# The last 16 input channels and the bias of two layers as 17 fp32 rows instead of six slots of bf16 parts

## The diff under test

In the first and third layer (`split(L)` is false) the last 16 channels and the bias are 17 rows of fp32. `WqkvR` and `W1R` hold these rows twice, at row 0 and at row 32, so that two products can stand in two row groups of the array. They are shared by both layers and reloaded for the third. The second layer keeps the bf16 parts, and only its five cuts of weights are left.

```diff
-    CUTS = [(0, None), (0, 0), (1, None), (1, 0), (1, 1), (1, 2), (1, 3), (2, None), (2, 0)]
-    CUT_AT = {(0, 2): 2, (0, 4): 3, (1, 2): 4, (1, 5): 5, (2, 2): 6, (2, 5): 7, (3, 2): 8}
+    CUTS = [None, 0, 1, 2, 3]
+    CUT_AT = {(0, 4): 0, (1, 2): 1, (2, 2): 2, (3, 2): 3, (4, 2): 4}
+    PAIR = 32
+    KR = CR + 1
...
+    def split(L):
+        return EXPERTS[L] > 1
+
+    def rest_rows(L):
+        return SR if split(L) else PAIR + KR
...
-        WqkvS = sb("WqkvS", [SR + 3, NL, 3 * C], BF16)
+        WqkvS = sb("WqkvS", [SR + 3, 3 * C], BF16)
+        WqkvR = sb("WqkvR", [PAIR + KR, 3 * C])
+        W1R = sb("W1R", [PAIR + KR, FF])
...
+            def load_rest(into, dst, w, bias, n):
+
+                for at, cols in ((0, n), (PAIR, min(n, FF if n == FF else 2 * C))):
+                    load(into, dst[at:at + CR, 0:cols], w[P:C, 0:cols])
+                    load(into, dst[at + CR:at + KR, 0:cols], bias[0:cols].unsqueeze(0))
+
             load_modulation(0)
             load_x(0)
-            load_short(0)
             load_qkv(0)
+            sp.wait_ge(rest_set, 1)
+            load_rest(qr_in, WqkvR, t["qkv"][0], t["b_qkv"][0], 3 * C)
             for b in range(1, B):
                 load_x(b)
             load_modulation(1)
             load_modulation(2)
-            load_short(1)
+            load_rest(w1r_in, W1R, t["w1"][0][0], t["b1"][0][0], FF)
...
-            load_short(2)
-            load_short(3)
+            load_short(0)
+            load_short(1)
...
-                for c in {0: (4, 5), 1: (6, 7), 2: (8,)}.get(u, ()):
+                for c in {1: (2,), 2: (3,), 3: (4,)}.get(u, ()):
                     load_short(c)
+                if u == 3:
+                    written(sp, ("v", B - 1))
+                    load_rest(qr_in, WqkvR, t["qkv"][2], t["b_qkv"][2], 3 * C)
+                if u == B + 1:
+                    written(sp, ("g", B - 1, 1))
+                    load_rest(w1r_in, W1R, t["w1"][2][0], t["b1"][2][0], FF)
...
+            nc.gpsimd.memset(WqkvR[:, :], 0.0).then_inc(rest_set, 1)
+            nc.gpsimd.memset(xh[:, :, C:P + SR], 0.0).then_inc(xh_set, 1)
+            for L in (0, 2):
+                link(nc.gpsimd.memset(modr[:, L, :, :], 0.0))
+                nc.gpsimd.memset(modr[:, L, 0:4:3, :], 1.0).then_inc(rest_set, 1)
...
-                release(nc.scalar.activation(hF[:, :], D(("t1", u))[0:SR, T:2 * T], ACT.Identity,
-                                               scale=modr[:, L, 1, b:b + 1], bias=modr[:, L, 0, b:b + 1]),
+                r = rest_rows(L)
+                release(nc.scalar.activation(hF[0:r, :], D(("t1", u))[0:r, T:2 * T], ACT.Identity,
+                                               scale=modr[0:r, L, 1, b:b + 1], bias=modr[0:r, L, 0, b:b + 1]),
...
-                nc.vector.tensor_copy(xh[:, :, C:P + SR].rearrange("p n (s r) -> p n s r", r=CR),
-                                      xh[:, :, P:C].unsqueeze(2).to_broadcast([P, NT, SLOTS - 1, CR])
-                                      ).then_inc(xh_copied, 1)
+                if split(LN_ORDER[n][1] // B):
+                    nc.vector.tensor_copy(xh[:, :, C:P + SR].rearrange("p n (s r) -> p n s r", r=CR),
+                                          xh[:, :, P:C].unsqueeze(2).to_broadcast([P, NT, SLOTS - 1, CR])
+                                          ).then_inc(xh_copied, 1)
+                else:
+                    if n == 0:
+                        dve.wait_ge(xh_set, 1)
+                    nc.vector.tensor_copy(xh[:, :, P + PAIR:C + PAIR], xh[:, :, P:C]).then_inc(xh_copied, 1)
...
-            cut_weights(0)
-            cut_input(0)
             normalise(ln_no(1, 1), 1)
             second_parts(0)
             key_rows(1)
-            cut_input(1)
             second_parts(1)
             link(nc.vector.memset(h2S[:, :], 1.0))
             nc.vector.memset(G[FR:FR + 1, :, FC, :], 1.0).then_inc(consts, 1)
@@ -1503,7 +1538,6 @@
                 modulation(L)
             norm_1(2)
             normalise(ln_no(1, 2), 2 % B)
-            cut_weights(1)
             for h in range(0, H, 2):
                 maxima(0, h)
                 if h == H // 2 + 2:
@@ -1513,7 +1547,6 @@
             written(dve, name)
             nc.vector.tensor_copy(grow[:, 0:C], D(name)[:, 0:C])
             release(nc.vector.tensor_copy(grow[0:64, C:2 * C], D(name)[0:64, C:2 * C]), name)
-            cut_input(2)
...
-                    if g == 2 and u >= 1 and (u - 1) // B != 1:
-                        if u == NU:
-                            rotate(1)
-                        cut_mlp_input(u - 1)
-                        if u == NU:
-                            rotate_input(2)
-                            rotate(2)
-                    if g == H // 2 - 1 and u + 3 < NU and norm_at(u)[1] < g:
+                    if g == 2 and u == NU:
+                        rotate(1)
+                        rotate_input(2)
+                        rotate(2)
+                    if g == H // 2 - 1 and u + 3 < NU and norm_at(u)[1] < g and split((u + 3) // B):
...
+                        dve.wait_ge(qr_in, 2 * 16 * 4)
+                        centre(WqkvR[:, 0:2 * C], gmr)
...
+                if not split(L):
+                    if u % B == 0:
+                        pe.wait_ge(qr_in, 16 * 4 * (L // 2 + 1))
+                    names = [("qk", u, j) for j in range(2)]
+                    d = [d_take(name) for name in names]
+                    for k in range(2):
+                        both = [(d[j][0:c, k * T:(k + 1) * T], slice((lo + k) * c, (lo + k + 1) * c), PAIR * j)
+                                for j, (lo, hi) in enumerate(QKJ[L]) if lo + k < hi]
+                        for o, cols, at in both:
+                            mm(o, Wqkv[:, L, cols], hT[:, :], start=True, stop=False)
+                        last = [mm(o, WqkvR[at:at + KR, cols], hF[at:at + KR, :], start=False, stop=True)
+                                for o, cols, at in both]
+                        for j, (lo, hi) in enumerate(QKJ[L]):
+                            if lo + k == hi - 1:
+                                d_give(last[j], names[j])
+                    return
...
-                    last = mm(o, hS[:, k * P:(k + 1) * P], WqkvS[:, L, 2 * C:3 * C], start=False, stop=True)
+                    h, w = (hS, WqkvS) if split(L) else (hF[0:KR], WqkvR[0:KR])
+                    last = mm(o, h[:, k * P:(k + 1) * P], w[:, 2 * C:3 * C], start=False, stop=True)
...
-                for c in range(lo, hi):
-                    rows = P if c < FC else FR
-                    o = A(name)[0:rows, c % FC, :]
-                    mm(o, W1[L][:, e, c * P:c * P + rows], h2T[:, :], start=True, stop=False)
-                    if c == 0 and e == 0:
-                        pe.wait_ge(h2s_done, u + 1)
-                        if u % B == 0:
-                            pe.wait_ge(w_cut, CUTS.index((L, EXPERTS[L] - 1)) + 1)
-                    last = mm(o, W1S[L][:, e, c * P:c * P + rows], h2S[:, :], start=False, stop=True)
+                if not split(L):
+                    if part == 0 and u % B == 0:
+                        pe.wait_ge(w1r_in, 16 * 4 * (L // 2 + 1))
+                    both = [(c, P if c < FC else FR, PAIR * i) for i, c in enumerate(((0, 2), (1, 3), (4,))[part])]
+                    for c, rows, at in both:
+                        mm(A(name)[0:rows, c % FC, :], W1[L][:, e, c * P:c * P + rows], h2T[:, :],
+                           start=True, stop=False)
+                    for c, rows, at in both:
+                        last = mm(A(name)[0:rows, c % FC, :], W1R[at:at + KR, c * P:c * P + rows],
+                                  h2F[at:at + KR, :], start=False, stop=True)
+                else:
+                    for c in range(lo, hi):
+                        rows = P if c < FC else FR
+                        o = A(name)[0:rows, c % FC, :]
+                        mm(o, W1[L][:, e, c * P:c * P + rows], h2T[:, :], start=True, stop=False)
+                        if c == 0 and e == 0:
+                            pe.wait_ge(h2s_done, u - B + 1)
+                            if u % B == 0:
+                                pe.wait_ge(w_cut, len(CUTS))
+                        last = mm(o, W1S[:, e, c * P:c * P + rows], h2S[:, :], start=False, stop=True)
```

More of the change, by code:

```diff
@@ L294, in cond_sequence_kernel @@
         Wqkv = sb("Wqkv", [P, NL, 3 * C])
-        WqkvS = sb("WqkvS", [SR + 3, NL, 3 * C], BF16)
+        WqkvS = sb("WqkvS", [SR + 3, 3 * C], BF16)
+        WqkvR = sb("WqkvR", [PAIR + KR, 3 * C])
+        W1R = sb("W1R", [PAIR + KR, FF])
         gm = sb("gm", [P, 2 * H])
-        gmr = sb("gmr", [SR + 3, 2 * H])
+        gmr = sb("gmr", [PAIR + KR, 2 * H])
         Wp = sb("Wp", [P, NL, OG, C])
         W1 = [sb(f"W1_{L}", [P, EXPERTS[L], FF]) for L in range(NL)]
-        W1S = [sb(f"W1S_{L}", [SR + 3, EXPERTS[L], FF], BF16) for L in range(NL)]
+        W1S = sb("W1S", [SR + 3, NE, FF], BF16)
```

(34 more changed lines are left out.)

## The computation

```python
h = modulate(layernorm(x), shift_msa, scale_msa)
qkv = h @ W_qkv + b_qkv                  # 144 -> 432
x = x + gate_msa * (softmax(q k^T * 9**-0.5) v @ W_proj + b_proj)   # 16 heads of 9
h = modulate(layernorm(x), shift_mlp, scale_mlp)
x = x + gate_mlp * (gelu(h @ W1 + b1) @ W2 + b2)                    # 144 -> 576 -> 144
# block 2: sum over the 2 best of 4 experts; block 3: q and k are layer-normed per head
# last: x + (x U) (expm(A) - 1) U^T, U from qr(P), A skew from the condition
```

## The kernel as it stood

| | before |
|---|---|
| median of 3 runs | 671.16 us (669.26 to 675.68) |
| profiled execution | 668.94 us |
| span of its trace | 667.2 us |
| TensorE busy | 461.7 us (69%) |
| VectorE busy | 451.7 us (68%) |
| ScalarE busy | 318.7 us (48%) |
| GpSimd busy | 272.8 us (41%) |
| mean granted TensorE clock | 0.766 |

### Profiler output for the unedited kernel

How to read it: one execution, slowest core, us unless ns; L and a number is a source line. 1 busy time by engine, 2 the same in 40 slices (tenths; PEclk the granted TensorE clock), 3 DMA queues, 4 the chain that set the end, 5 groups by cost and what they waited for, 6 DMA issues and landing times.

```text
span 667.2 us, 11082 instructions
## 1 busy us (share of the span) xinstructions
PE 461.7 (69%) x3478; PEld 279.6 (42%) x3478; DVE 451.7 (68%) x1410; ACT 318.7 (48%) x454; POOL 272.8 (41%) x659
## 2 busy tenths in 40 slices
PE   2535966745736747567956987797699566886876
PEld 1302423413413424335744654475367433554544
DVE  7465687878878877766477665667675767647362
ACT  1312532623624525526837773593668275263521
POOL 6310156666656565555442552354235525101100
PEclk9755556756757857767977996698779779679999
DMA  7530621610200101102000020011002000100000
GB/s 197 154 89 1 195 81 44 205 50 7 74 15 28 55 0 55 28 0 81 2 2 0 4 78 2 0 40 44 1 0 69 14 1 29 54 1 1 2 10 27
DMA packets 47515, 29.04 MB, mean 44 GB/s; under 512 B 6036, under 2 KB 45534, under 8 KB 47332
## 3 DMA queue, kind: packets, MB, share of 16 engines
q1 hardware_dynamic: 46486, 27.90, 14.5%
q10 hardware_dynamic: 972, 0.44, 0.4%
HBM read 22.28 MB, written 5.94 MB: 42 GB/s over the span
## 4 chain that ended last, share of the span: by engine, by line
PE 38%; DVE 26%; issue 15%; POOL 11%; ACT 5%; DMA 2%; SPq 2%; ACTq 1%; POOLq 0%; DVEq 0%
PE A L1942 11%; PE D L1965 7%; DVE nm L1208 3%; PE O L1772 3%; PE D L1733 3%; DVE sc L1218 3%; PE A L1947 2%; DVE xh L1142 2%; DVE vb L1410 2%; DVE Pt L1273 2%; PE D L1977 2%; POOL qsc L799 2%; POOL qsc L804 2%; DVE cut L1093 2%; DVE nm L1220 2%
## 5 line engine op out<-in xcount | busy, mean ns | idle before, releaser
L1003 ACT ACTIVATE PT<-A 128x1024 f32<-128x1024 f32 x96 | 98.1, 1022 | 75.9 <-PE A L1758 75.5
L1942 PE MATMUL A<-h2T,W 128*128 128x256 f32 (+1 forms) x240 | 91.1, 474 | 0.4
L1733 PE MATMUL D<-KS,QS 54*128 54x256 bf16 x384 | 45.6, 320 | 62.4 <-DVE nm L1208 57.2
L929 ACT CAST sc<-D 128x512 bf16<-128x512 f32 x96 | 55.8, 584 | 69.2 <-PE D L1733 69.0
L797 POOL TENSOR_SCALAR qsc<-vb 64x1 f32<-64x1 f32 x64 | 19.3, 302 | 162.1 <-DVE vb L1410 162.1
L1208 DVE TENSOR_REDUCE nm<-D 128x2 bf16<-128x512 f32 x96 | 66.3, 691 | 24.6 <-PE D L1733 23.8
L1772 PE MATMUL O<-PT,V 128*32 128x256 f32 x768 | 66.1, 466 | 6.4 <-DVE ob L1239 5.9
L751 POOL TENSOR_TENSOR rstd<-ve,mhalf 128x2 f32<-128x2 f32 x24 | 16.9, 703 | 88.3 <-DVE ve L1134 88.3
L1942 PEld LDWEIGHTS A<-h2T,W 128*128 128x128 f32 (+1 forms) x240 | 42.5, 223 | 23.1 <-issue 18.2
L1733 PEld LDWEIGHTS D<-KS,QS 54*128 54x128 bf16 x384 | 14.9, 101 | 86.4 <-issue 54.8
L959 ACT ACTIVATE G<-A 128x1024 f32<-128x1024 f32 (+1 forms) x48 | 33.4, 701 | 30.6 <-PE A L1947 29.7
(11 more groups left out here) (277 smaller groups left out, 995.8 us busy)
## 6 DMA issues: line engine op xcount, KB each, us to landing
parts_scratch<-parts SPq DMA_DIRECT2D x36, 144.0 KB
QS<-parts_scratch SPq DMA_DIRECT2D x144, 36.0 KB
KS<-parts_scratch SPq DMA_DIRECT2D x132, 36.0 KB
W<-in_L_cond_w_dram SPq DMA_DIRECT2D x10, 288.0 KB
gates<-gates_scratch SPq DMA_DIRECT2D x3, 576.0 KB, 5.3
W<-in_L_cond_W_dram SPq DMA_DIRECT2D x1, 1134.0 KB
WF<-in_L_cond_w_dram SPq DMA_DIRECT2D x5, 216.0 KB
x<-in_x_dram SPq DMA_DIRECT2D x4, 144.0 KB, 3.6
```

The lines of the kernel that those rows point to most:

```text
L929: release(nc.scalar.copy(sc[:, h // 2, :, :], D(name)[:, :].rearrange("p (n k) -> p n k", n=NT)), name)
L1003: release(nc.scalar.activation(PT[:, n % NPT, :, :], A(name)[:, :, :], ACT.Exp, scale=SCALE), name)
L1733: last = mm(d[e][:, k * T:(k + 1) * T], QS[i][rows, h // 2, k * P:(k + 1) * P], KS[i][rows, h // 2, :], start=True, stop=True)
L1942: mm(o, W1[L][:, e, c * P:c * P + rows], h2T[:, :], start=True, stop=False)
```

## Measured

Run time went up by 6.8%.

| | before | after |
|---|---|---|
| median | 670.21 us (667.9 to 675.68, 4 runs) | 716.91 us (714.8 to 717.13, 4 runs) |
| ratio | 1 | 1.0677 (95%: 1.0608 to 1.0746) |
| span of the trace | 667.2 us | 715.2 us |
| TensorE busy | 461.7 us | 544.3 us |
| VectorE busy | 451.7 us | 411.8 us |

The account below looks back on a forecast made before the run. The prediction took VectorE's in-order work, not TensorE, to set the end in the first layer. It summed 21 us saved and 5 us added to -16 us, forecasting 655 us, range 642 to 669.

Parts of the forecast that it names:

- the price of the fp32 rows on TensorE: First and third layer: fp32 products replacing bf16 remainders add 2 us and 3 us, 5 us in all.
- The dropped cuts and transfers give 21 us.: Fill and first layer: input cuts 7 us, weight cuts 6, fill 4, wait for a transfer 4, all saved.
- the fill and the transfer: Before the first projection: 4 us saved on cuts there, 4 us on VectorE's 7.05 us wait for a transfer.
- input and weight cuts: In or before the first layer: half of eight input cuts save 7 us, two weight cuts at 3.3 us save 6.
- Pairs share the array.: Products of few rows on TensorE: two in different row groups should overlap, as four score matmuls took 0.61 us.
- The strongest way to the other side: Row pairs do not overlap and TensorE sets the third layer: some 7 us a batch, 683 us; slower by over 1%: 0.08.
- Three fp32 slots cost 2.55 us for 1.05 us: Hidden layer: three fp32 slots replace five bf16 ones, 2.55 against 1.05 us; the projections add about as much again.
- Most of that fits into idle time.: First layer: TensorE's idle time takes most added work, leaving 2 us; third: dropped cuts pay for part, leaving 3 us.

## Afterwards

### Why the prediction was wrong

It forecast 655 us and a faster kernel; the kernel took 716.91 us, 6.8% more. The step that failed is the price of the fp32 rows on TensorE: idle time was to take in nearly all of it, and 2 us in the first layer and 3 us in the third were left, 5 us in all. It cost 63 us: that is how far the changed kernel (1.0677 of the time before) lies from one with the same dropped cuts and bf16 products in place of the fp32 rows (0.9732). In the traces of these two the stretch to the fifth output projection, the fill and the first layer, is 25.5 us longer, where the prediction had 2; the third layer 24.0 us, where it had 3; and the second layer between them, where it had nothing, 15.8 us.

The main cause is the clock: with 17 rows the array was left at the half clock (1.2 of 2.4 GHz) in stretches where it had been, and with 64 rows is again, at the full one. With the same products, pairs and order, but each product padded with zero weights from 17 to 64 rows, in row groups of 64 for 32, the kernel ran at 1.0000 of the time before (0.9978 to 1.0022), where the 17-row form ran at 1.0677. That is 45.4 us by the ratios and 41.7 us by the medians. How much of it the rows make, and how much the group they stand in, stays open: 32 rows in the groups of the changed kernel ran at 1.0536, so the rows alone gave some 9 us. Why products of 17 rows go with the lower clock was not shown either. From 611 to 693 us, two batches of the third layer, the granted clock of the changed kernel was 0.61 and 0.69; in the 64-row form the same two batches had 0.87 and 0.89.

Point by point:

- *The dropped cuts and transfers give 21 us.* Nearly right as a sum. With the cuts dropped and bf16 products on constant tiles in their place, the kernel ran at 0.9732, 18.0 us less. The parts were off: the first output projection began 11.0 us earlier (102.2 against 113.2 us), where 8 us were counted for the fill and the transfer, and from it to the fifth one only 3.4 us more were gained, where 13 us were counted for input and weight cuts, some of which stand ahead of the first projection. That VectorE's cuts were covered there by the steps between VectorE and GpSimd would fit this, but was not shown; part of the gain was lost again before the fifth projection, where the granted clock was 0.64 against 0.69.
- *Pairs share the array.* Right: a pair, four instructions, took 1.15 us where two products in a row take 1.70 us. The Trainium skill, "TensorE: Matmul & The Clock Gate", Part 3, says that products in different row groups run at the same time; the trace agrees, with 1.15 us. The strongest way to the other side, that the pairs do not overlap, was therefore not the one that came true.
- *Three fp32 slots cost 2.55 us for 1.05 us, and the projections as much again, about 3 us a batch.* Too small. At the half clock a hidden layer took 2.05 + 1.15 + 2.00 + 1.16 + 1.04 + 1.04 = 8.4 us against 5 x (0.85 + 0.21) = 5.3 us; the projections of q and k 5.3 us against 3.2 us; the values 3.1 us against 1.3 us. That is 7 us a batch more. Part of it is a stop at every change between the 128-row form and a row group: 2.00 + 1.16 us for what would stream in 1.71 + 0.85 us, so 0.30 us for each of two changes, an estimate by the 0.85 us of an fp32 product. The Trainium skill, "TensorEngine Tiling (Array Packing)", Key Properties, says that a change of the tiling mode drains the engine; the trace fits that, with these 0.30 us.
- *Most of that fits into idle time.* In part right where the clock is not lost: from the form with bf16 products (0.9732) to the 64-row pairs (1.0000) all of it cost 18.0 us by the ratios, 2.25 us a batch of the 7, and 23.6 us by the medians (651.61 and 675.21 us, on two chips). So fp32 rows without the lost clock would have used up about what the cuts gave. The prediction's 5 us were 13 to 19 us too small here. The clock is not quite the same in these two either: in one batch of the third layer the 64-row form had 0.89 and the form with bf16 products 1.00.
- *The clock was not in the sum at all.* All its prices were taken at the half clock, and none of the sentences asked whether the stretches that had the full clock would keep it. The kernel before had 1.00 from 617 to 645 us, and the changed one 0.69 in that batch.

The balance in time against the kernel before, by the ratios: -18.0 us for the cuts, +18.0 us for fp32 rows with 64-row pairs, +45.4 us for 17 rows in groups of 32 instead of 64 in groups of 64; sum +45.4 us. The sum comes out by construction, since each term is a difference of two ratios, and it checks none of them. The medians differ by 46.7 us.

### What to carry to other kernels

When a change swaps short full-height products for long ones of few rows, price it at both clock levels and ask which stretches now have the full clock: a lost clock slows every product in the stretch, not only the changed ones. If such a product must be thin, padding it with zero rows is a cheap test: 64 rows in groups of 64 made the whole difference between 1.07 and 1.00 here, while 32 rows in the old groups only came to 1.05. To see whether a saved cost is real, bring the old products back on constant tiles: the 18 us that the dropped cuts give were there all the time, hidden under a larger loss.

### What the runs showed of the hardware

- Two kernels with the same number of TensorE instructions in the same order, 17 rows in groups of 32 or 64 rows in groups of 64 in the fp32 products of the last channels, had 544.3 and 480.8 us of TensorE busy time. At the half clock an instruction took the same in both (pairs of 1.15 and 1.16 us), so the rows and their groups made no difference to a product's own time, only to the clock that was granted.
- More busy time did not go with a higher clock: 35.12 us busy of 37 us had 0.69, and 27.98 us of 31 us had 0.89.
- With 32 rows in the groups of 32 the effect was not even: a batch of the second layer had the 0.84 of the 64-row form, and a batch of the first layer the 0.64 of the 17-row form.
- The clock digits of the first slices can mislead. The page of the changed kernel shows 9 for the first five, but at 12.59 us two fp32 products took 1.99 us, as at 126.55 us, where they took 2.00 us in a stretch granted the half clock.
